# Finding a row by a two-level search in the sorted list instead of a table in memory: a graph kernel on one core

## The diff under test

The table in memory, its first filling and both sets of transfers on it go. Instead, preparation writes `run_ends`, the destinations in 196 rows of 128, with all but the last of each run marked so that they match nothing, and spreads the first destination of each row over all partitions (`tile_first`). In the second block, VectorE counts for each source how many of the 196 firsts are not above it (`count_tiles`, four instructions a step, two steps ahead, and `pick_tiles`), GpSimd gathers that row of `run_ends` (four transfers a step instead of eight), and VectorE compares the row with the source and adds up the position of the match (`match`, four instructions a step, ahead of `add_bias`). `find_rows` puts the row numbers together behind the last step. Besides: in preparation, the weights that the products need are loaded first, and work that waits for the others comes later; at the end of the second block, the first four units of edge layer 1 are gathered into buffers of their own (`early`); the last step's rows are stored before the norms of the step before; TensorE's program in the edge layers is unrolled instead of looped.

The diff, cut to its core:

```diff
-    m.row_of_node = nc.dram_tensor("row_of_node", (N * WORDS, 1), I32).ap()
+    m.run_ends = nc.dram_tensor("run_ends", (TILES, P), F32).ap()
...
-        own = sb("own", [125, N // 125, WORDS], I32)
...
-            sp.wait_ge(owned, 1)
-            sp.dma_start(m.row_of_node.rearrange("(p n) c -> p (n c)", p=125),
-                         own.rearrange("p n c -> p (n c)")).then_inc(own_out, 16)
-
...
+            sp.wait_ge(ends_ready, 2)
+            sp.dma_start(m.run_ends[0:HI, :], ends[:, 0, :]).then_inc(ends_out, 16)
+            sp.dma_start(m.run_ends[HI:TILES, :], ends[0:LO, 1, :]).then_inc(ends_out, 16)
...
+        first_loads = [
             (W2[:, :, :], a["W2"].rearrange("l k n -> k l n")),
             (Wf[:, :, :], a["Wf"].rearrange("(l k) n -> k l n", k=P)),
+            (W1[:, 0, :], a["W1"][1]), (W1[:, 1, :], a["W1"][2]),
+            (b2[:, :], a["b2"].rearrange("l k -> k l")),
+        ]
+        loads = [
+            (m.W1_0[:, :], a["W1"][0]),
             (m.Wq[:, :], a["Wq"]), (m.Wk[:, :], a["Wk"]), (m.Wv[:, :], a["Wv"]), (m.Wo[:, :], a["Wo"]),
             (m.b1[:, :], a["b1"].rearrange("l k -> k l")),
-            (b2[:, :], a["b2"].rearrange("l k -> k l")),
...
-            nc.gpsimd.iota(own[:, :, :], pattern=[[1, N // 125], [0, WORDS]], base=0, channel_multiplier=N // 125
-                           ).then_inc(owned, 1)
-            nc.gpsimd.iota(m.slot_row[:, :], pattern=[[P, TILES + WORDS - 1]], base=N, channel_multiplier=1
-                           ).then_inc(iota_done, 1)
...
-            pe.wait_ge(w_in, 16 * W_DMAS)
+            pe.wait_ge(w_first, 16 * FIRST_DMAS)
...
+            for q in (3, 0, 1):
+                nc.tensor.transpose(pT[q][:, 0:P], rows_f[:, q, 0, :], m.ident[:, :])
+                last = nc.tensor.transpose(pT[q][:, P:TILES], rows_f[0:LO, q, 1, :], m.ident[0:LO, 0:LO])
+                last.then_inc(turned, 1)
+            pe.wait_ge(cols_ready, 3)
+            pe.wait_ge(ones_ready, 1)
+            nc.tensor.matmul(pT[1][:, 0:TILES], ones[:, :], cols[0:1, 0, :], start=True, stop=True
+                             ).then_inc(turned, 1)
...
+            dve.wait_ge(goes_on_ready, 2)
+            nc.vector.scalar_tensor_tensor(out=ends[:, 0, :], in0=goes_on[:, 0, :], scalar=float(SKIP),
+                                           in1=rows_f[:, 0, 0, :], op0=ALU.mult, op1=ALU.add
+                                           ).then_inc(ends_ready, 1)
+            nc.vector.scalar_tensor_tensor(out=ends[0:LO, 1, :], in0=goes_on[0:LO, 1, :], scalar=float(SKIP),
+                                           in1=rows_f[0:LO, 0, 1, :], op0=ALU.mult, op1=ALU.add
+                                           ).then_inc(ends_ready, 1)
...
+            store(STEPS - 1, last=True)
             store_norms(STEPS - 2)
-            store(STEPS - 1, last=True)
...
-            def step(i, norms=True):
+            def count_tiles(i):
+                for k in range(CHUNK):
+                    col = bass.DynSlice(i * CHUNK + k, 1)
+                    nc.vector.tensor_scalar(below[:, k, :], m.tile_first[:, :], m.src_f[:, col], 0.0, ALU.is_le,
+                                            ALU.add, accum_out=count[:, col]).then_inc(counted, 1)
+            def pick_tiles(i):
+                dve.wait_ge(counted, CHUNK * (i + 1))
+                cols = bass.DynSlice(i * CHUNK, CHUNK)
+                nc.vector.tensor_scalar(tile_of[:, cols], count[:, cols], 1.0, 0.0, ALU.subtract, ALU.max
+                                        ).then_inc(tile_ready, 1)
+            def match(i, h):
+                dve.wait_ge(ends_loaded[h], 32 * (i + 1))
+                reuse(dve, matched[h], i)
+                for j in range(ER):
+                    col = bass.DynSlice(i * CHUNK + h * ER + j, 1)
+                    last = nc.vector.scalar_tensor_tensor(out=hit[h][:, j, :], in0=ends_in[h][:, j, :],
+                                                          scalar=m.src_f[:, col], in1=m.slot_pos[:, :],
+                                                          op0=ALU.is_equal, op1=ALU.mult,
+                                                          accum_out=found[:, col])
+                last.then_inc(matched[h], 1)
+            def find_rows():
+                for h in range(2):
+                    dve.wait_ge(matched[h], STEPS)
+                nc.vector.scalar_tensor_tensor(out=count[:, :], in0=tile_of[:, :], scalar=float(P), in1=found[:, :],
+                                               op0=ALU.mult, op1=ALU.add).then_inc(rows_found, 1)
+                dve.wait_ge(rows_found, 1)
+                nc.vector.tensor_tensor(count[:, :], count[:, :], m.src_f[:, :], ALU.subtract).then_inc(rows_found, 1)
+                dve.wait_ge(rows_found, 2)
+                nc.vector.scalar_tensor_tensor(out=count[:, :], in0=found[:, :], scalar=0.0, in1=count[:, :],
+                                               op0=ALU.is_gt, op1=ALU.mult).then_inc(rows_found, 1)
+                dve.wait_ge(rows_found, 3)
+                nc.vector.tensor_tensor(m.src_row[:, :], count[:, :], m.src_f[:, :], ALU.add).then_inc(rows_found, 1)
+            def step(i, norms=True, ahead=True, found_all=False):
                 mask(i)
                 sums(i, 0)
+                if ahead:
+                    count_tiles(i + 2)
                 if norms:
                     first_norm(i - 1, 0)
                     first_norm(i - 1, 1)
+                if ahead:
+                    pick_tiles(i + 2)
                 sums(i, 1)
+                match(i, 0)
+                match(i, 1)
+                if found_all:
+                    find_rows()
                 if norms:
                     add_bias(i - 1)
                     second_norm(i - 1)
                 add_constant(i, 0)
                 add_constant(i, 1)
 
+            for i in range(2):
+                count_tiles(i)
+                pick_tiles(i)
             step(0, norms=False)
             step(1)
-            with dve.Fori(2, STEPS) as i:
+            with dve.Fori(2, STEPS - 2) as i:
                 step(i)
+            step(STEPS - 2, ahead=False)
+            step(STEPS - 1, ahead=False, found_all=True)
             first_norm(STEPS - 1, 0)
             first_norm(STEPS - 1, 1)
             add_bias(STEPS - 1)
...
                             in_offset=bass.IndirectOffsetOnAxis(ap=m.dst_idx[:, col:col + 1], axis=0),
                         ).then_inc(gathered[h], 16)
 
-            def put_slots(n):
-                for col in range(n * CHUNK, (n + 1) * CHUNK):
-                    nc.gpsimd.indirect_dma_start(
-                        out=m.row_of_node.rearrange("(n w) o -> n (w o)", w=WORDS),
-                        in_=m.slot_row[:, col:col + WORDS], in_offset=None,
-                        out_offset=bass.IndirectOffsetOnAxis(ap=m.slot_to[:, col:col + 1], axis=0),
-                        bounds_check=N - 1, oob_is_err=False,
-                    ).then_inc(slots_put, 16)
-
-            def find_rows(n):
-                for col in range(n * CHUNK, (n + 1) * CHUNK):
-                    nc.gpsimd.indirect_dma_start(
-                        out=m.src_row[:, col:col + 1], out_offset=None, in_=m.row_of_node,
-                        in_offset=bass.IndirectOffsetOnAxis(ap=m.src_word[:, col:col + 1], axis=0),
-                    ).then_inc(rows_found, 16)
-
-            half = STEPS // 2
-            gather(0)
-            for i in range(half):
-                gather(i + 1)
-                put_slots(2 * i)
-                put_slots(2 * i + 1)
-            put_slots(2 * half)
-
-            pool.wait_ge(slots_put, 16 * TILES)
-            for i in range(half, STEPS - 1):
-                gather(i + 1)
-                find_rows(2 * (i - half))
-                find_rows(2 * (i - half) + 1)
-            find_rows(2 * half)
-            pool.wait_ge(rows_found, 16 * TILES)
+            def load_ends(i):
+                pool.wait_ge(tile_ready, i + 1)
+                for h in range(2):
+                    if i > 0:
+                        pool.wait_ge(matched[h], i)
+                    for j in range(ER):
+                        col = i * CHUNK + h * ER + j
+                        nc.gpsimd.indirect_dma_start(
+                            out=ends_in[h][:, j, :], out_offset=None, in_=m.run_ends,
+                            in_offset=bass.IndirectOffsetOnAxis(ap=tile_of[:, col:col + 1], axis=0),
+                        ).then_inc(ends_loaded[h], 16)
+            for i in range(STEPS):
+                gather(i)
+                load_ends(i)
+            pool.wait_ge(rows_found, 4)
+            for h in range(2):
+                pool.wait_ge(y1_stored[h], 16 * STEPS)
+                pool.wait_ge(rows_stored[h], 32 * STEPS)
+            for col in range(EARLY * ER):
+                nc.gpsimd.indirect_dma_start(
+                    out=m.early[col // ER][:, col % ER, :], out_offset=None, in_=m.y1_table,
```

(112 more changed lines are left out.)

## The program it belongs to

```python
def _gin_conv(h, src, dst, eps, W1, b1, W2, b2):
    agg = segment_sum(h[src], dst, num_segments=50000)
    z = (1.0 + eps) * h + agg
    return relu(z @ W1 + b1) @ W2 + b2
# h0 = x; h1, h2, h3 by three rounds; out = concat(h0, h1, h2, h3) @ Wf + bf
x = _layernorm(x + out)
# attention: Q = x[src] @ Wq, K = x[dst] @ Wk, V = x[dst] @ Wv, softmax over the edges of a destination
x = _layernorm(x + attention(x, edge_attr, src, dst))
```

## Baseline

| what | before |
|---|---|
| median of three runs | 2169.95 us |
| the profiled execution: time, span | 2182.53 us, 2180.8 us |
| busy over the span: TensorE, VectorE, ScalarE, GpSimd | 84%, 69%, 55%, 73% |
| preparation: last instruction of VectorE starts | 46.88 us |
| nodes and first layer: first transfer, first and last work on TensorE | 52.75 us, 55.38 us, about 1076 us |
| edge layer 1: first gather | 1093.22 us |
| mean granted clock of TensorE | 0.931 of full speed |

### Its profile

The page is one execution under the profiler, slowest core; times in us unless marked ns, Lnnn a source line. Parts: engine busy times, 40 slices in busy tenths (PEclk is TensorE's granted clock), DMA queues, the critical chain, the costliest instruction groups (busy, mean ns, idle before and its releaser), DMA issues. The chain is left out here.

```text
span 2180.8 us, 45773 instructions
## 1 busy us (share of the span) xinstructions
PE 1838.9 (84%) x11647; PEld 1534.5 (70%) x11647; DVE 1504.1 (69%) x5481; ACT 1209.3 (55%) x2859; POOL 1585.8 (73%) x1586
## 2 busy tenths in 40 slices
PE   1999999999999999999756666577777988888884
PEld 1899999999998988989644444455555766666663
DVE  2477777777777777777757676799993666556663
ACT  0556556565565565555446665577773455555554
POOL 2777777777777777777577775777766677777766
PEclk9999999999999999999989999655558999999997
DMA  3556656656656556565457777455553222222210
GB/s 114 161 186 190 205 182 197 205 178 202 197 169 212 181 181 207 173 198 194 143 153 199 198 201 195 126 145 149 146 136 102 61 61 61 62 60 61 58 33 14
DMA packets 347747, 321.22 MB, mean 147 GB/s; under 512 B 79871, under 2 KB 259970, under 8 KB 347268
## 3 DMA queue, kind: packets, MB, share of 16 engines
q1 hardware_dynamic: 293684, 244.75, 34.6%
q0 software_dynamic: 50176, 74.55, 14.4%
q10 hardware_dynamic: 3808, 1.06, 0.2%
HBM read 138.65 MB, written 186.04 MB: 149 GB/s over the span
## 5 line engine op out<-in xcount | busy, mean ns | idle before, releaser
L1049 POOL DMA_INDIRECT gs_l<-y_table,src_row x392 | 397.3, 1013 | 154.9 <-issue 91.2
L1062 PE MATMUL pt_l<-ident,gs_l 128*128 128x128 f32 x392 | 107.1, 365 | 185.2 <-DMA gs_l<-y_table,src_row 184.9
L887 POOL DMA_INDIRECT gs<-in_x_dram,src_idx x196 | 190.1, 970 | 99.3 <-issue 58.8
L1384 POOL DMA_INDIRECT gs_at<-x_table,src_row x196 | 197.0, 1005 | 77.8 <-issue 56.5
L1394 POOL DMA_INDIRECT out_dram<-fin_at,final_to x196 | 199.0, 1016 | 72.4 <-issue 57.8
L907 POOL DMA_INDIRECT src_row<-row_of_node,src_word x196 | 204.1, 1042 | 59.8 <-issue 59.8
L898 POOL DMA_INDIRECT row_of_node<-slot_row,slot_to x196 | 196.2, 1001 | 59.8 <-issue 59.5
L891 POOL DMA_INDIRECT gd<-in_x_dram,dst_idx x196 | 188.0, 959 | 59.8 <-issue 59.8
L1062 PEld LDWEIGHTS pt_l<-ident,gs_l 128*128 128x128 f32 x392 | 48.2, 170 | 257.2 <-issue 131.5
L853 DVE TENSOR_TENSOR u<-ob,cf 128x512 f32<-128x512 f32 x98 | 67.5, 689 | 181.6 <-PE ob L637 177.9
L616 PE MATMUL yb<-MG,r 128*128 128x128 f32 x1568 | 191.0, 275 | 0.0
(11 more groups left out here) (210 smaller groups left out, 5385.3 us busy)
## 6 DMA issues: line engine op xcount, KB each, us to landing
x_in<-in_x_dram SPq DMA_DIRECT2D x98, 256.0 KB
y_table<-y1s SPq DMA_DIRECT2D x98, 256.0 KB
y_table<-y2s SPq DMA_DIRECT2D x98, 256.0 KB, 3.8
x_table<-x1s SPq DMA_DIRECT2D x98, 256.0 KB, 2.1
out_dram<-fins SPq DMA_DIRECT2D x98, 256.0 KB, 3.1
skip_in_l<-skip_rows SPq DMA_DIRECT2D x196, 128.0 KB
dst_wide<-dst_list SPq DMA_DIRECT2D x49, 256.5 KB
y_table<-rows_s SPq DMA_DIRECT2D x98, 128.0 KB
```

What stands on the lines that cost most here:

```text
L887: nc.gpsimd.indirect_dma_start(out=gs[h][:, j, :], out_offset=None, in_=a["x"], in_offset=bass.IndirectOffsetOnAxis(ap=m.src_idx[:, col:co ...
L1049: nc.gpsimd.indirect_dma_start(out=gs[q][:, j, :], out_offset=None, in_=src_table, in_offset=bass.IndirectOffsetOnAxis(ap=m.src_row[:, col ...
L1062: last = nc.tensor.transpose(pt[q % 2][:, j * P:(j + 1) * P], gs[q][:, j, :], m.ident[:, :])
L1384: nc.gpsimd.indirect_dma_start(out=gs[q][:, j, :], out_offset=None, in_=m.x1_table, in_offset=bass.IndirectOffsetOnAxis(ap=m.src_row[:, co ...
```

## Timing with the edit

Slower: a run takes 2.7% more time than it did.

The kernel after takes 2228.43 us (median of four executions, 2227.25 to 2229.34) against 2169.72 us before: a ratio of 1.027, 95% interval 1.0252 to 1.0288. It is slower by 58.7 us.

A forecast was written before the change was run, and what follows sets the result against it. The prediction took TensorE to bound the node block, with VectorE in a loop over the output rows; 70 us lost there less 28 us given back (20 preparation, 8 early gathers) made 42 us slower, 2212 us, range 2175 to 2255 us.

The forecast's parts named there:

- the loop over the only buffer of output rows: Node block: VectorE and TensorE form a 19.5 us loop, which the search makes 22.5 us, 1.5 us over TensorE's step.
- The search: VectorE, node block, a step: four matches 1.1 us, four counts 1.6 us, rounding and its wait 0.3 us; estimate 3.0 us.
- The slack: Node block: the 19.5 us loop of VectorE and TensorE has about 1.5 us to spare in TensorE's 21.2 us step.
- The sum itself: Whole kernel: some 70 us lost over 47 node-block steps, less 28 us given back, makes 42 us slower, 2212 us.
- The prediction's way to a faster kernel: Node block: counts and matches of about 0.2 us each almost fit the slack; about 2150 us, chance of faster 0.17.
- A third size: preparation: Preparation: its first product no longer waits until 35.61 us for loads queued with the big table's writing; about 20 us gained.
- The handover: Start of edge layer 1, which began gathering only at 1093.22 us: eight early gathers are worth about 8 us.

## Looking back

### Why the prediction was right, and which of its steps were not

The prediction was 2212 us, in a range of 2175 to 2255 us: 70 us lost in the node block, 28 us given back in preparation and in edge layer 1. Measured were 2228.43 us.

**The main cause.** The kernel is slower because VectorE's counts and matches, 2.45 us a step, were put into the stretch of VectorE's work that TensorE waits for. The step of the node block went from 20.54 us, TensorE's own work, to 22.45 us, and the block from 1039.8 to 1125.5 us. With the same instructions moved into VectorE's wait between the two halves of the output rows, the step was 20.54 us again and the kernel took 2134.39 us instead of 2228.43 us. With those instructions alone added to the kernel before, nearly all of its steps were 22.45 to 22.48 us and it took 79.4 us more, profiled execution against profiled execution.

**Right: an engine that is not busy throughout can still set the step.** The prediction held that VectorE, with 222 of 300 us busy before, is in a loop with TensorE and has only a small slack there, so that the search costs time although VectorE was idle for 78 of 300 us. That holds: TensorE stood still for 21 to 23 us in each 300 us.

**Right only while VectorE sets the step: GpSimd.** The prediction held that GpSimd's transfers set no end in the node block. In the kernel after, this is so: GpSimd's busy time fell from 229 to 165 us of 300, and the steps became no shorter. In the kernel before, it is not quite so. GpSimd had 16 transfers a step; one took mostly 0.94 to 1.0 us, with 0.30 us to the next and almost no wait between, which makes an estimate of 20 to 21 us a step, as much as TensorE's 20.54 us. In the middle of the block it waited 1.37 us for the last slots, with four transfers more than in other steps, and from there on TensorE waited in about every other step for rows that GpSimd had gathered:

```profile
568.06 0.99 POOL L887 DMA_INDIRECT gs<-in_x_dram,src_idx  x1 [1.37 <-DMA row_of_node<-slot_row,slot_to]
...
617.16 0.95 POOL L887 DMA_INDIRECT gs<-in_x_dram,src_idx  x1 [0.30 <-issue]
618.41 0.95 POOL L891 DMA_INDIRECT gd<-in_x_dram,dst_idx  x1 [0.30 <-issue]
...
622.62 0.44 PE L647 MATMUL e<-ident,gs 128*128 128x128 f32 x2 [0.46 <-DMA gd<-in_x_dram,dst_idx]
```

So some steps of the second half were longer than 20.54 us, 6.5 us in all, the last two steps left out. With the search moved into VectorE's wait, where GpSimd has 12 transfers a step, these waits are gone and the block took 1034.2 us, 5.6 us less than before. No run changed the number of transfers alone.

**Wrong: which loop.** The prediction took the loop over the only buffer of output rows: VectorE takes the first half, TensorE works out the second, VectorE takes that. In the trace of the kernel after, TensorE never waited there. It waited 1.65 us a step for ScalarE's ReLU of the edges, which ScalarE holds behind the square roots of the second norm, and these wait for VectorE's moments. With ScalarE's square roots put behind that ReLU, TensorE's wait moved to the output buffer, the step was 22.17 us and the kernel 2212.76 us. So the predicted loop exists and comes second, 0.28 us shorter. In the kernel before, the rows of ScalarE and TensorE show how close the first one was:

```profile
609.50 0.30 ACT L744 ACTIVATE std<-mv,eps 128x4 f32<-128x4 f32 x1 [1.69 <-DVE mv L818]
609.70 0.76 ACT L713 ACTIVATE r<-chain,beta,scale 128x512 f32<-128x512 f32 x1
610.36 0.46 ACT L730 ACTIVATE re<-e,b 128x256 f32<-128x256 f32 x1
...
611.62 0.60 PE L660 MATMUL e<-re,MG 128*128 128x256 f32 x2
```

ScalarE already waited 1.69 us for the moments there. In the kernel after, TensorE starts the edge rows 630.63 - 630.12 = 0.51 us behind the start of that ReLU when it waits for it. Here it starts 1.26 us behind, so 0.75 us were spare. That is one of the longer steps; by TensorE's own step the slack was 20.54 - (22.45 - 2.45) = 0.54 us, and 2.45 us were put into it. The loop that the prediction named had 20.54 - (22.17 - 2.45) = 0.82 us.

**Two sizes wrong, in opposite directions.** The search was put at 3.0 us and measured 2.45 us: the counts on 196 columns had been scaled from an operation on 128 to 0.41 us each, and each took 0.33 us, so that 68 more columns cost 0.06 us and not 0.14 us; the rounding of the counts, put at 0.3 us with its wait, takes 0.07 us from its start to the next one's. The slack was put at 1.5 us and was 0.54 us, because it was that of another loop, and because the step of 21.2 us was read from one pair of rows in the second half of the block, and that very step holds the 0.46 us in which TensorE waited for gathered rows; in the first half nearly all steps were 20.54 us. So in the first half 1.91 us a step were lost where 1.5 us had been forecast, in the second, where some steps had been longer before, less: 85.7 us in the block by the traces, against 70 us.

The sum itself has a slip: from its own figures (a step of 21.2 us, a loop of 19.5 us, 22.5 us with the search) the slack is 1.7 us, and the loss 1.3 us a step, 61 us over 47 steps and not 70 us. That the forecast came within 17 us is in part luck: the search was put 0.55 us too long and the slack 0.96 us too wide, which cancel in part, and the block's larger loss (16 us) is balanced by larger gains outside it (14 us). The prediction's way to a faster kernel fails too: with eight operations of 0.2 us, 1.6 us would have stood against 0.54 us of slack, some 1.1 us a step too much, over 47 steps about 50 us, more than the 42 us gained elsewhere. What made the kernel faster was another place for the search, not a shorter search.

**A third size: preparation.** It became 29.7 us shorter in the traces, against a forecast of 20 us. The queue of the kernel before shows its loads coming late; then loads of the same lists in the kernel after:

```profile
7.74 0.25 SPq L243 DMA_DIRECT2D row_of_node<-own  x1
...
11.89 6.58 SPq L248 DMA_DIRECT2D rows_i<-dst_list  x1
18.52 7.65 SPq L250 DMA_DIRECT2D rows_i<-dst_list  x1
26.21 5.92 SPq L248 DMA_DIRECT2D rows_i<-src_list  x1
```

```profile
8.41 0.34 SPq L251 DMA_DIRECT2D rows_i<-dst_list  x1
8.79 0.33 SPq L253 DMA_DIRECT2D rows_i<-dst_list  x1
9.17 0.34 SPq L251 DMA_DIRECT2D rows_i<-src_list  x1
```

Behind the writing of the big table, issuing one load of the sorted lists took up to 7.65 us; without it, 0.34 us. The weights, issued from ScalarE's queue, were late as well: the last of them was issued at 14.91 us before, and the first product, which waited for it, started at 35.61 us; after, it started at 6.78 us. The Trainium skill (page "DMA: Bandwidth & Descriptors", section "Issuing engines are not separate DMA queues") says that transfers of all issuing engines end on the same DMA engines and interleave; this trace agrees, with those 35.61 us. The kernel after also waits for fewer loads ahead of its first product. Which of the two alone would have shortened preparation by how much was not tried; the lists of the kernel before were all issued only at 32.6 us, so the smaller wait alone could not have started their work before that.

**The handover was sized somewhat low.** Edge layer 1 became 12.5 us shorter with its first four units gathered early, against a forecast of 8 us. Its parts (the early gathers, the unrolled program) were not taken apart. The gains of preparation and of edge layer 1 together, 42 us by the traces, are about half of the 85.7 us that the block lost. With the search moved to the idle time, the profiled execution was 49.5 us under that of the kernel before: 30.0 us of it in preparation, 5.6 us in the node block, 12.9 us in the two edge layers, about 1 us in attention. By the medians it is 34 us (2134.39 us); the profiled execution of the kernel before lay 12.8 us over its median.

### What to carry to other kernels

Before work is moved to an engine because it has idle time, find where in the step that idle time lies and what the other engines wait for: 2.45 us in VectorE's critical stretch cost 86 us, the same 2.45 us in its wait cost nothing. Look also at whether an engine waits at all, and not only at its busy share: GpSimd was busy for 229 of 300 us before, and gaps of 0.30 us between its transfers were the rest. Follow the chain through every engine's own order, not only over the buffers: an instruction that is ready stands behind one that is not (here a ReLU behind a square root), and several loops of nearly the same length can hide behind each other, so that freeing the longest gains only the distance to the next. Read the step that a slack is measured against from many steps, and where the bounding engine never waits.

### What the runs showed of the hardware

An operation on VectorE with an accumulated output appears as two rows, the operation and a read of the accumulator (0.42 and 0.09 us for 196 columns). The rows overlap: the next operation starts together with the read, and four of them start 0.33 us apart. On 128 columns such an operation took 0.28 us from start to start, and one without an accumulated output 2.13 / 8 = 0.27 us. The Trainium skill (page "VectorE: DVE Perf Modes", section "Two Vector instructions with no wait between them") says that such an operation is two instructions; the trace agrees.
